# The first two attention inputs' low parts, and the third input's copy, moved ahead of the last closing steps of the stage before

## The chip, the cores and the metric

The kernel runs on one core of a Trainium2 chip. The metric is the device time of one execution in microseconds (us); three runs of the kernel before gave 753.44, 755.92 and 751.25 us, median 753.44 us. Five things work beside each other on the core and meet only in semaphores: TensorE (matrix products and transposes; PE in the profile, PEld for its weight loads), VectorE (DVE), ScalarE (ACT), GpSimd (POOL) and the DMA queues, here issued by SyncE (SP). Each engine takes its own instructions strictly in the order in which the program wrote them, so an instruction that waits holds up all that stand behind it on its engine.

## The reference, cut to what matters

A batch of 16 images with 64 channels and 16 x 16 = 256 places goes through six stages. The change lies at the seam between the first two, which are (shapes and helpers left out):

```python
# L0: linear attention over a group-normalised x, with a residual
xn  = rmsnorm(gn(x), g1)
q, k, v = split(w_qkv @ xn)                 # 4 heads of 32; 4 memory columns go ahead of k and v
q = softmax(q, over the 32) * 32 ** -0.5
k = softmax(k, over the places)
out = (context := k @ v.T).T @ q            # by head
x = x + rmsnorm(w_out @ out + b_out, g2)
# L1: plain attention over the 256 places, one head
qk = w_qk @ x ; q, k = qk[:32], qk[32:] ; v = w_v @ x
m  = softmax(q.T @ k / sqrt(32)) ;  x = gamma * (v @ m.T) + x
# then L2 attention, L2 mixture of experts, L3 attention, L3 mixture of experts, on tokens
t = t + L2_attn(ln(t)); t = t + L2_ffn(ln(t)); t = t + L3_attn(ln(t)); t = t + L3_ffn(ln(t))
```

## The kernel before, in words

All tokens stay in SBUF as `T`, 128 partitions x 32 blocks x 64 channels. L0, L1 and L3 work on pairs of images: eight pairs, `PAIRS = 8`, four token blocks each. A stage is a software pipeline: at step s, pair s enters, pair s-1 is in its middle and pair s-2 (in L1 also s-3) is closed. Each stage has one Python generator for each engine; a generator writes its instructions into that engine's stream and stops at marks (`yield s`, `yield s, "mo"`). The order of two stages on an engine is written out by hand in `build` (lines 231 to 401): `until(z, half)` runs the stage L0 (`z`) to the mark `half` = 8, `until(a, 0)` then runs L1 (`a`) to the end of its step 0, `finish(z)` writes the rest of L0. No scheduler changes that order. `walk` (line 106) writes the first `peel` and the last steps out one by one and the ones between as a hardware loop of two steps; marks exist only for steps written out.

L0 is `phase_first`. Its step s has on TensorE the k product (L534), the transposes of exp(k) (L543, L546), the output weights of pair s-2, `MO` (L553), the q and v products (L561), the context of pair s-1 (L572, L574), the transposes of q (L579) and the output of pair s-2 (L586). VectorE masks the context into `cx` (L744), scales `MO` into `mm` (L714), and closes a pair with four steps: `oo` (L749, adds the bias to the output in PSUM, which frees the PSUM), `os` (L753, squares), two on `oss` (L756, L758). GpSimd then does `orn`, `og`, `on` and the sum into `T` (L781 to L792), and between pairs makes low parts of weights (L768).

L1 is `phase_small_attention`, which L3 uses too. A product in it is made of a high and a low part of its operand. For pair s: GpSimd copies the pair's tokens twice side by side, `sa_xd` (L1058); TensorE transposes them, "XT" below (L914); ScalarE casts the result to the high part `sa_xh` (L970); VectorE subtracts that from it, which is the **low part** `sa_xl` (L1005). One step later TensorE makes q and k from both parts, "QK" below (L907, L908: four matmuls of 512 columns); ScalarE copies them (L965, L966); VectorE makes their low parts `sa_qh` (lower half) and `sa_kl` (L1008, L1010); TensorE makes v, "V" below (L935, L936: eight matmuls). Two steps later come the scores, "S" (L926, L927), VectorE's maximum (L997, L1001) and ScalarE's exponential (L978); three steps later the transposes of the probabilities, "PT" (L899), and the product with v (L947).

Waits that matter here: XT of pair 0 writes the PSUM bank that L0's k used, so all of L0's `kexp` must be done; QK of a pair waits for its `sa_xl` and for the `sa_kl` of the pair before; V writes the bank in which L0's `MO` and output stood, so it waits for all eight `oo`; XT of a pair waits for its `sa_xd`; and the copy of pair s waits for the `T` sums of L0 and for XT of pair s-1:

```python
def after_l0(pool, s):
    pool.wait_ge(s0["t1"], known(s, half - 1) + 1)   # known: s where it is a number, 7 in a loop
```

so a copy inside the hardware loop waits for all eight sums, and one that is written out for its own pair's alone.

Of the kernel before, what the change touches and what calls it, by code (L numbers as in the profile page):

```python
# [127 lines left out]
def finish(program):  # L128
    for _ in program:
        pass  # L130
# [25 lines left out]
def build(nc, x_feat, x_tok, weights, small, consts, vmem, out):  # L156
    ctx = ExitStack()
    with ctx:
# [72 lines left out]
        with nc.Block() as block:  # L231
            @block.tensor
            def _(pe):
                z, a, k, f, b, g = (x.tensor(pe) for x in (l0, l1, l2, f2, l3, f3))
                until(z, half)
                pe.wait_ge(s0["kexp"], half)
                until(a, 0)
                pe.wait_ge(s0["qsub"], half)
                pe.wait_ge(s0["vc"], half)
                pe.wait_ge(s0["c_in"], 32)  # L240
                pe.wait_ge(s0["w_lo"], 1)
                until(a, (1, "xt"))
                finish(z)
                pe.wait_ge(s0["oadd"], half)
                pe.wait_ge(s0["tkc"], half)
                pe.wait_ge(s0["ctxm"], half)
                pe.wait_ge(s0["tqc"], half)
                until(a, half)
                pe.wait_ge(sa["lo"], half)
                until(k, (0, 0))  # L250
                until(a, (half + 1, "s"))
                pe.wait_ge(s0["w_lo"], half + 1)
                pe.wait_ge(s0["w0"], 5)
                pe.wait_ge(sa["qklo"], half)
                until(k, (0, 2))
                until(a, (half + 2, "pt"))
                pe.wait_ge(sa["exp"], half)
                until(k, (0, 3))
                finish(a)
                pe.wait_ge(sa["ptc"], half)  # L260
                pe.wait_ge(sa["t"], half)
                pe.wait_ge(sa["vc"], half)

                until(k, (B, 0))
                pe.wait_ge(sk["kc"], B)
                pe.wait_ge(sk["v2c"], B)
                until(f, "x")
                until(k, (B, 2))
                until(f, "lg")
                until(k, (B + 1, 1))  # L270
                pe.wait_ge(cs["exp"][2], B)
                until(f, (0, 0))
                finish(k)
                pe.wait_ge(cs["exp"][3], B)
                pe.wait_ge(sk["gc"], B)
                pe.wait_ge(qs["qc"][1], B)
                pe.wait_ge(sk["t"], B)

                until(f, (NC - 1, 12))
                pe.wait_ge(ff["wtc"], NC)  # L280
                until(b, 0)
                until(f, (NC, 1))
                pe.wait_ge(ff["gelu"], NB * NC)
                until(b, (1, "xt"))
                finish(f)
                pe.wait_ge(ff["t"], NC)
                until(b, 1)
                pe.wait_ge(ff["part"], EP * NC)
                pe.wait_ge(ff["yb"], EP * NC)

                until(b, half)
                pe.wait_ge(sa["lo"], 2 * half)
                until(g, "x")
                until(b, (half + 1, "pt"))
                until(g, "lg")
                until(b, (half + 2, "pt"))
                pe.wait_ge(sa["qklo"], 2 * half)
                until(g, (0, 0))
                finish(b)
                pe.wait_ge(sa["exp"], 2 * half)  # L300
                pe.wait_ge(sa["ptc"], 2 * half)
                pe.wait_ge(sa["t"], 2 * half)
                finish(g)

            @block.scalar
            def _(act):
                z, a, k, f, b, g = (x.scalar(act) for x in (l0, l1, l2, f2, l3, f3))
                until(z, half)
                act.wait_ge(s0["c_in"], 32)
                until(a, 0)  # L310
                finish(z)
                until(a, half)
                until(k, (0, 0))
                until(a, half + 1)
                until(k, (0, 2))
                finish(a)
                until(k, (B, 0))
                until(f, "hi")
                until(k, (B + 1, 1))
                until(f, (0, 0))  # L320
                finish(k)
                until(f, (NC - 1, 13))
                until(b, 0)
                finish(f)
                until(b, half)
                until(g, "hi")
                finish(b)
                finish(g)

            @block.vector  # L330
            def _(dve):
                z, a, k, f, b, g = (x.vector(dve) for x in (l0, l1, l2, f2, l3, f3))
                until(z, half)
                until(a, 0)
                finish(z)
                until(a, half - 2)
                until(k, "norm")
                until(a, half)
                until(k, (0, 1))
                until(a, half + 1)  # L340
                until(k, (0, 2))
                finish(a)
                until(k, (B - 1, 0))
                until(f, "norm0")
                until(k, (B - 1, 3))
                until(f, "norm1")
                until(k, (B, 1))
                until(f, "lo")
                until(k, (B + 1, 0))
                until(f, "chosen")  # L350
                until(k, (B + 1, 1))
                until(f, "gates")
                finish(k)
                until(f, (NC - 2, 1))
                until(b, "norm")
                until(f, (NC - 1, 2))
                until(b, 0)
                until(f, (NC, 0))
                until(b, (1, "qk"))
                finish(f)  # L360
                until(b, half - 2)
                until(g, "norm0")
                until(b, half - 1)
                until(g, "norm1")
                until(b, half)
                until(g, "lo")
                until(b, (half + 1, "max"))
                until(g, "chosen")
                until(b, half + 1)
                until(g, "gates")  # L370
                finish(b)
                finish(g)

            @block.gpsimd
            def _(pool):
                z, a, k, f, b, g = (x.gpsimd(pool) for x in (l0, l1, l2, f2, l3, f3))
                until(z, half - 3)
                pool.wait_ge(s0["c_in"], 32)
                until(a, 0)
                until(z, half - 1)  # L380
                until(a, 1)
                finish(z)
                finish(a)
                until(k, (B - 1, 1))
                until(f, ("centred", 0))
                until(k, (B - 1, 2))
                until(f, ("half", 0))
                until(k, (B - 1, 3))
                until(f, "norm0")
                until(k, (B, 1))  # L390
                until(f, ("centred", 1))
                until(k, (B, 2))
                until(f, ("half", 1))
                until(k, (B, 3))
                until(f, "norm1")
                until(k, (B + 1, 0))
                until(f, "gap")
                finish(k)
                finish(f)
                finish(b)  # L400
                finish(g)

            @block.sync
            def _(sp):
                l0.sync(sp)
                f3.sync(sp)


def phase_first(nc, sb, sem, psum, T, w_hl, par, con, sel, vm, neg_half, euler, zero1, w_raw,
# [183 lines left out]
    def scalar(act):  # L593
# [13 lines left out]
        def step(s, p):  # L607
            q = 1 - p
            if live(s - 1, PAIRS):
                act.wait_ge(s_["tk"], s)  # L610
                need(act, s_["ctx"], s - 2)
                nc.scalar.copy(ekt[q][:, :], EKT)
                nc.scalar.copy(ekm[q][:, :], EKM).then_inc(s_["tkc"], 1)
            if live(s, PAIRS):
                act.wait_ge(s_["kmax"], 2 * s + 2)
                need(act, s_["tk"], s - 1)
# [21 lines left out]
    def vector(dve):  # L638
# [65 lines left out]
        def step(s, p):  # L704
# [7 lines left out]
            if live(s - 2, PAIRS):  # L712
                dve.wait_ge(s_["mo"], s - 1)
                nc.vector.scalar_tensor_tensor(out=mm[p][:, :, :], in0=MO.rearrange("p (u c) -> p u c", u=2), scalar=SCALE,  # L714
                                               in1=kz[p][:, 3, :].unsqueeze(2).to_broadcast([P, 2, C]),
                                               op0=ALU.mult, op1=ALU.mult).then_inc(s_["moc"], 1)
            if live(s - 1, PAIRS):
                dve.wait_ge(s_["qexp"], s)
                nc.vector.tensor_reduce(qz[:, :], heads(qs[q][:, :, :]), AX, ALU.add).then_inc(s_["qsum"], 1)
# [21 lines left out]
            if live(s - 1, PAIRS):  # L741
                dve.wait_ge(s_["ctx"], s)
                need(dve, s_["mo"], s - 2)
                nc.vector.tensor_tensor(cx[q][:, :, :], CX.rearrange("p (u m) -> p u m", u=2),  # L744
                                        cst("heads").unsqueeze(1).to_broadcast([P, 2, P]), ALU.mult).then_inc(s_["ctxm"], 1)
            if live(s - 2, PAIRS):
                dve.wait_ge(s_["ot"], s - 1)
                need(dve, s_["ogain"], s - 2)
# [119 lines left out]
def phase_small_attention(nc, tag, buf, bank, T, W, ident, neg_half, normed, bq, bk, bv, gain, scale, again, ready):  # L868
# [179 lines left out]
    def gpsimd(pool):  # L1048
        def step(s, p):
# [8 lines left out]
                    last = nc.gpsimd.tensor_copy(xd[p][:, :, j, :], T[:, ds(U * s, U), :])  # L1058
                last.then_inc(s_["xd"], 1)
            yield s  # L1060
        yield from walk(pool, 2, PAIRS, PAIRS, step)
    return Phase(tensor, scalar, vector, gpsimd)


# [725 lines left out]
```

## Time and profile before

| what | before |
|---|---|
| runs | 753.44, 755.92, 751.25 us, median 753.44 |
| profiled execution | 754.04 us, its span 752.2 us |
| busy share of the span | PE 93%, ACT 67%, DVE 64%, PEld 58%, POOL 28% |
| granted TensorE clock, mean | 0.966 |
| all DMA queues | 4.4% of 16 engines' span |

The times come from runs without the profiler, the rest from one profiled execution. The span goes from the first to the last instruction; 1.84 us of the execution lie around it. A granted clock of 1.00 is TensorE's full 2.4 GHz, 0.50 is 1.2 GHz.

### The profile page before, as it was taken

The numbers are of one execution on the slowest core, as the hardware profiler recorded it, in microseconds if no ns is written. First come the engines' busy times: TensorE is split into PE (matmuls) and PEld (weight loads), VectorE is DVE, ScalarE is ACT, GpSimd is POOL, SyncE is SP. The second block draws the span as 40 slices with busy tenths as digits, with TensorE's granted clock in tenths as the row PEclk, the third lists the DMA queues.
The fourth block names the chain that finished last, engine by engine and source line by source line (L and its number), as shares of the span: only waits on it lengthen the run. The fifth ranks groups of instructions, "written<-read, shape, count | busy, mean of one in ns | idle before, by whom it ended". The sixth has DMA issues, their size and how long they took to land.

```text
span 752.2 us, 14064 instructions
## 1 busy us (share of the span) xinstructions
PE 698.1 (93%) x4100; PEld 434.6 (58%) x4100; DVE 479.8 (64%) x1517; ACT 500.6 (67%) x1276; POOL 213.3 (28%) x381
## 2 busy tenths in 40 slices
PE   2699789989999999998999999997997999999997
PEld 1377679956666666655445554544887455455543
DVE  4589658868787787774555555546797455555543
ACT  1367447768888888876676666664665666666664
POOL 0138730033534435452222221133242111212200
PEclk9899959989999999999999999999999999999999
DMA  7600000000000000000000000000000000000000
GB/s 209 176 1 1 1 1 2 0 1 2 0 0 0 1 0 0 0 1 2 0 1 0 1 0 0 1 1 0 1 0 1 1 9 7 9 7 7 1 8 14
DMA packets 3398, 8.85 MB, mean 12 GB/s; under 512 B 404, under 2 KB 2840, under 8 KB 2968
## 3 DMA queue, kind: packets, MB, share of 16 engines
q1 hardware_dynamic: 3352, 8.29, 4.1%
q8 instruction: 22, 0.36, 0.2%
q14 instruction: 24, 0.20, 0.1%
HBM read 7.24 MB, written 1.05 MB: 11 GB/s over the span
## 4 chain that ended last, share of the span: by engine, by line
PE 81%; DVE 9%; ACT 4%; DMA 3%; issue 2%; SPq 1%; POOL 0%; ACTq 0%; DVEq 0%; POOLq 0%
PE psum L1440 17%; PE psum L1429 10%; PE psum L1129 9%; PE psum L1430 8%; PE psum L1142 8%; DMA w_raw<-weights 3%; PE psum L1424 2%; PE psum L1448 2%; PE psum L1116 2%; PE psum L899 2%; PE psum L947 2%; DVE sa_sm L997 2%; PE psum L572 1%; PE psum L1180 1%; PE psum L907 1%
## 5 line engine op out<-in xcount | busy, mean ns | idle before, releaser
L1509 ACT ACTIVATE ff_h<-psum,par 128x512 f32<-128x512 f32 x256 | 174.3, 688 | 107.4 <-PE psum L1430 105.8
L1440 PE MATMUL psum<-ff_h,par 128*64 128x512 f32 x512 | 138.4, 619 | 0.1
L1216 ACT ACTIVATE l_pr<-psum,l_nm 128x256 f32<-128x256 f32 x256 | 118.2, 480 | 17.6 <-DVE l_nm L1248 17.5
L1429 PE MATMUL psum<-ff_xh,w_hl 128*128 128x512 f32 x256 | 114.6, 448 | 1.7 <-DVE T L1027 1.2
L1430 PE MATMUL psum<-ff_xl,w_hl 128*128 128x512 f32 x256 | 101.5, 397 | 0.0
L1429 PEld LDWEIGHTS psum<-ff_xh,w_hl 128*128 128x128 f32 x256 | 48.4, 189 | 74.3 <-ACT ff_h L1509 66.0
L1606 DVE TENSOR_TENSOR ff_part<-psum,ff_yb 128x512 f32<-128x512 f32 x48 | 33.2, 691 | 91.1 <-ACT ff_yb L1499 90.7
L1245 DVE TENSOR_REDUCE l_sm<-psum 128x4 f32<-128x1024 f32 x64 | 78.2, 1222 | 20.3 <-PE psum L1129 19.3
L1129 PE MATMUL psum<-l_kk,l_qq 64*128 64x256 f32 x512 | 74.2, 409 | 2.0 <-ACT l_pr L1216 2.0
L1672 POOL TENSOR_TENSOR ff_ex<-euler,ff_dm 128x4 f32<-128x4 f32 x16 | 16.1, 1007 | 195.4 <-DVE ff_dm L1537 195.4
L1142 PE MATMUL psum<-l_pr,l_wz 128*64 128x256 f32 x512 | 69.3, 391 | 0.6 <-POOL l_wz L1307 0.6
L1307 POOL TENSOR_TENSOR l_wz<-par,l_rz 128x128 f32<-128x128 f32 x128 | 48.3, 398 | 61.5 <-DVE l_rz L1241 61.4
L1129 PEld LDWEIGHTS psum<-l_kk,l_qq 64*128 64x128 f32 x512 | 45.1, 189 | 19.3 <-issue 14.6
L1216 ACT ACTIVATION_READ_ACCUMULATOR l_pr<-psum,l_nm 128x1 f32 x256 | 54.3, 212 | 0.0
L1430 PEld LDWEIGHTS psum<-ff_xl,w_hl 128*128 128x128 f32 x256 | 48.7, 190 | 5.7
L1440 PEld LDWEIGHTS psum<-ff_h,par 128*64 128x64 f32 x512 | 25.4, 135 | 44.2 <-issue 40.3
L1142 PEld LDWEIGHTS psum<-l_pr,l_wz 128*64 128x64 f32 x512 | 31.3, 136 | 30.4 <-issue 21.2
L1499 ACT ACTIVATE ff_yb<-psum,par 128x512 f32<-128x512 f32 x64 | 43.5, 680 | 2.4 <-PE psum L1440 2.4
L1609 DVE TENSOR_TENSOR ff_acc<-ff_acc,ff_part 128x512 f32<-128x512 f32 x48 | 36.0, 750 | 1.6
L978 ACT ACTIVATE sa_pr<-psum,sa_nm 128x256 f32<-128x256 f32 x64 | 29.4, 471 | 8.8 <-DVE sa_nm L1001 8.8
L997 DVE TENSOR_REDUCE sa_sm<-psum 128x2 f32<-128x512 f32 x32 | 21.9, 686 | 16.6 <-PE psum L927 16.6
L947 PE MATMUL psum<-sa_vs,sa_pts 128*128 128x64 f32 x256 | 31.4, 276 | 0.9 <-DVE T L1027 0.9
(222 smaller groups left out, 1351.2 us busy)
## 6 DMA issues: line engine op xcount, KB each, us to landing
w_raw<-weights SPq DMA_DIRECT2D x2, 1508.0 KB, 16.4
par<-small SPq DMA_DIRECT2D x1, 1213.5 KB, 23.0
xf<-x_feat SPq DMA_DIRECT2D x8, 128.0 KB, 3.0
T<-x_tok SPq DMA_DIRECT2D x1, 1024.0 KB, 6.2
out<-T SPq DMA_DIRECT2D x8, 128.0 KB, 1.9
con<-consts SPq DMA_DIRECT2D x1, 292.0 KB, 19.8
con<-consts SPq DMA_DIRECT2D x1, 207.5 KB
w_raw<-weights SPq DMA_DIRECT2D x2, 96.0 KB
```

Source lines behind the costliest of these rows:

```text
L947: last = nc.tensor.matmul(O[:, i * C:(i + 1) * C], pts[:, u, t, a * P:(a + 1) * P], vs[q][:, u * TB + t, :], start=(t == 0), stop=(t == TB ...
L997: nc.vector.tensor_reduce(sm[:, ua], S[u].rearrange("p (a n) -> p a n", a=TB), AX, ALU.max)\
L1129: last = nc.tensor.matmul(unit(c % 2, par * TB + a), w, kk[bp][rows, :], start=True, stop=True)
L1142: last = nc.tensor.matmul(G[i][par * C:(par + 1) * C, :], wz[c][:, par, a, :], pr[c][:, par * TB + a, :], start=(half == 0 and a == 0), st ...
L1216: last = nc.scalar.activation(pr[c][:, u, :], unit(c % 2, u), ACT.Exp, bias=nm[c][:, u:u + 1], scale=SCALE, accum_out=z[c][:, u:u + 1])
L1245: nc.vector.tensor_reduce(sm[c][:, :], S_ALL[c % 2], AX, ALU.max).then_inc(s_["max"], 1)
L1307: last = nc.gpsimd.tensor_tensor(wz[c][:, par, :, :], wo4[:, :, c % 2, :], rz[c][:, par * TB:(par + 1) * TB].unsqueeze(2).to_broadcast([P, ...
L1429: nc.tensor.matmul(HP[i % 2], w, xh[p][:, :], start=True, stop=False)
L1430: nc.tensor.matmul(HP[i % 2], w, xl[p][:, :], start=False, stop=True).then_inc(s_["h"], 1)
L1440: nc.tensor.matmul(Y[g % 2][u * C:(u + 1) * C, :], w2[:, b * C:(b + 1) * C], f["h"][(2 * m + u) % 4][:, :], start=(m % HB == 0), stop=(m % ...
L1499: nc.scalar.activation(f["yb"][g % 2][:, :], Y[g % 2], ACT.Identity, bias=b2[:, g:g + 1]).then_inc(s_["yb"], 1)
L1509: nc.scalar.activation(f["h"][j % 4][:, :], HP[j % 2], ACT.Gelu, bias=b1[:, block_of(j):block_of(j) + 1]).then_inc(s_["gelu"], 1)
```

## The change

In the hand-written order of `build` some calls are moved or added, three marks are added to `phase_first` so that the order can stop there, and GpSimd's loop in `phase_small_attention` writes out four steps ahead of its hardware loop, not two (in L1 and in L3).

```diff
--- before.py
+++ after.py
@@ -232,8 +232,10 @@
             @block.tensor
             def _(pe):
                 z, a, k, f, b, g = (x.tensor(pe) for x in (l0, l1, l2, f2, l3, f3))
+                until(z, (half, "mo"))
+                pe.wait_ge(s0["kexp"], half)
+                until(a, (0, "xt"))
                 until(z, half)
-                pe.wait_ge(s0["kexp"], half)
                 until(a, 0)
                 pe.wait_ge(s0["qsub"], half)
                 pe.wait_ge(s0["vc"], half)
@@ -305,7 +307,7 @@
             @block.scalar
             def _(act):
                 z, a, k, f, b, g = (x.scalar(act) for x in (l0, l1, l2, f2, l3, f3))
-                until(z, half)
+                until(z, (half, "tkc"))
                 act.wait_ge(s0["c_in"], 32)
                 until(a, 0)
                 finish(z)
@@ -330,8 +332,10 @@
             @block.vector
             def _(dve):
                 z, a, k, f, b, g = (x.vector(dve) for x in (l0, l1, l2, f2, l3, f3))
-                until(z, half)
+                until(z, (half, "ctxm"))
                 until(a, 0)
+                until(z, (half + 1, "moc"))
+                until(a, (1, "qk"))
                 finish(z)
                 until(a, half - 2)
                 until(k, "norm")
@@ -379,6 +383,8 @@
                 until(a, 0)
                 until(z, half - 1)
                 until(a, 1)
+                until(z, half)
+                until(a, 2)
                 finish(z)
                 finish(a)
                 until(k, (B - 1, 1))
@@ -611,6 +617,7 @@
                 need(act, s_["ctx"], s - 2)
                 nc.scalar.copy(ekt[q][:, :], EKT)
                 nc.scalar.copy(ekm[q][:, :], EKM).then_inc(s_["tkc"], 1)
+                yield s, "tkc"
             if live(s, PAIRS):
                 act.wait_ge(s_["kmax"], 2 * s + 2)
                 need(act, s_["tk"], s - 1)
@@ -714,6 +721,7 @@
                 nc.vector.scalar_tensor_tensor(out=mm[p][:, :, :], in0=MO.rearrange("p (u c) -> p u c", u=2), scalar=SCALE,
                                                in1=kz[p][:, 3, :].unsqueeze(2).to_broadcast([P, 2, C]),
                                                op0=ALU.mult, op1=ALU.mult).then_inc(s_["moc"], 1)
+                yield s, "moc"
             if live(s - 1, PAIRS):
                 dve.wait_ge(s_["qexp"], s)
                 nc.vector.tensor_reduce(qz[:, :], heads(qs[q][:, :, :]), AX, ALU.add).then_inc(s_["qsum"], 1)
@@ -743,6 +751,7 @@
                 need(dve, s_["mo"], s - 2)
                 nc.vector.tensor_tensor(cx[q][:, :, :], CX.rearrange("p (u m) -> p u m", u=2),
                                         cst("heads").unsqueeze(1).to_broadcast([P, 2, P]), ALU.mult).then_inc(s_["ctxm"], 1)
+                yield s, "ctxm"
             if live(s - 2, PAIRS):
                 dve.wait_ge(s_["ot"], s - 1)
                 need(dve, s_["ogain"], s - 2)
@@ -1058,7 +1067,7 @@
                     last = nc.gpsimd.tensor_copy(xd[p][:, :, j, :], T[:, ds(U * s, U), :])
                 last.then_inc(s_["xd"], 1)
             yield s
-        yield from walk(pool, 2, PAIRS, PAIRS, step)
+        yield from walk(pool, 4, PAIRS, PAIRS, step)
     return Phase(tensor, scalar, vector, gpsimd)
```

What this makes of the order on three engines follows; the rows give line, operation, out<-in, shape and the semaphores waited for. The changed kernel's line numbers are 6 to 9 higher.

TensorE, from `MO` of pair 6 to XT of L1's pair 0, before (the last row is XT):

```order
L553 MATMUL psum<-par,cx 128x64 [waits l0_oadd,l0_moc,l0_ctxm]
L553 MATMUL psum<-par,cx 128x64
L572 MATMUL psum<-ekt,vv 128x128 [waits l0_vc,l0_tkc]
L572 MATMUL psum<-ekt,vv 128x128
L574 MATMUL psum<-ekm,vm 128x128
L572 MATMUL psum<-ekt,vv 128x128 x2
L574 MATMUL psum<-ekm,vm 128x128
L579 MATMUL psum<-con,qn 128x128 [waits l0_tqc,l0_qnorm]
L579 MATMUL psum<-con,qn 128x128 x3
L586 MATMUL psum<-mm,qt 128x64 [waits l0_oadd,l0_tqc,l0_moc]
L586 MATMUL psum<-mm,qt 128x64 x3
L914 MATMUL psum<-con,sa_xd 128x128 [waits sa_xd,l0_kexp]
```

and with the change:

```order
L559 MATMUL psum<-par,cx 128x64 [waits l0_oadd,l0_moc,l0_ctxm]
L559 MATMUL psum<-par,cx 128x64
L923 MATMUL psum<-con,sa_xd 128x128 [waits sa_xd,l0_kexp]
L923 MATMUL psum<-con,sa_xd 128x128 x3
L578 MATMUL psum<-ekt,vv 128x128 [waits l0_vc,l0_tkc]
L578 MATMUL psum<-ekt,vv 128x128
L580 MATMUL psum<-ekm,vm 128x128
L578 MATMUL psum<-ekt,vv 128x128 x2
L580 MATMUL psum<-ekm,vm 128x128
L585 MATMUL psum<-con,qn 128x128 [waits l0_tqc,l0_qnorm]
```

XT of pair 0 (`sa_xd`) now stands ahead of the context product of pair 7, not behind its output.

VectorE, from the end of the closing of pair 6, before:

```order
L758 TENSOR_SCALAR oss<-oss 128x4 [waits l0_osum]
L1005 TENSOR_TENSOR sa_xl<-psum,sa_xh 128x512 [waits sa_hi]
L714 SCALAR_TENSOR_TENSOR mm<-psum,kz 128x128 [waits l0_mo]
L749 TENSOR_TENSOR oo<-psum,par 128x256 [waits l0_ogain,l0_ot]
L753 TENSOR_TENSOR os_1<-oo 128x256 [waits l0_oadd]
L756 TENSOR_REDUCE oss<-os_1 128x4 [waits l0_osum]
L758 TENSOR_SCALAR oss<-oss 128x4 [waits l0_osum]
L762 CAST sel<-con 128x512 [waits c_in]
L1005 TENSOR_TENSOR sa_xl<-psum,sa_xh 128x512 [waits sa_hi]
L1008 SCALAR_TENSOR_TENSOR sa_qh<-psum,zero,sa_qh 64x512 [waits sa_qkhi]
L1010 SCALAR_TENSOR_TENSOR sa_kl<-psum,zero,sa_kh 128x512
L1035 COPY sa_vs<-psum 128x256 [waits sa_v]
```

and with the change, from `cx` of pair 7, which stands ahead of the closing of pair 6:

```order
L752 TENSOR_TENSOR cx<-psum,con 128x256 [waits l0_mo,l0_ctx]
L1014 TENSOR_TENSOR sa_xl<-psum,sa_xh 128x512 [waits sa_hi]
L758 TENSOR_TENSOR oo<-psum,par 128x256 [waits l0_ogain,l0_ot]
L762 TENSOR_TENSOR os_0<-oo 128x256 [waits l0_oadd]
L765 TENSOR_REDUCE oss<-os_0 128x4 [waits l0_osum]
L767 TENSOR_SCALAR oss<-oss 128x4 [waits l0_osum]
L721 SCALAR_TENSOR_TENSOR mm<-psum,kz 128x128 [waits l0_mo]
L1014 TENSOR_TENSOR sa_xl<-psum,sa_xh 128x512 [waits sa_hi]
L1017 SCALAR_TENSOR_TENSOR sa_qh<-psum,zero,sa_qh 64x512 [waits sa_qkhi]
L1019 SCALAR_TENSOR_TENSOR sa_kl<-psum,zero,sa_kh 128x512
L758 TENSOR_TENSOR oo<-psum,par 128x256 [waits l0_ogain,l0_ot]
L762 TENSOR_TENSOR os_1<-oo 128x256 [waits l0_oadd]
```

The low part `sa_xl` of pair 0 moved ahead of the four closing steps of pair 6, and that of pair 1 with `sa_qh` and `sa_kl` of pair 0 ahead of the four of pair 7 and of `sel`.

GpSimd, from the closing of pair 6, before:

```order
L781 TENSOR_TENSOR orn<-oss,neg_half 128x4 [waits l0_osum]
L782 TENSOR_TENSOR og<-oo,g2x 128x256
L787 TENSOR_TENSOR on<-og,orn 128x256 [waits l0_ogain,l0_orn]
L792 TENSOR_TENSOR T<-T,on 128x256 [waits l0_onorm]
L781 TENSOR_TENSOR orn<-oss,neg_half 128x4 [waits l0_osum]
L782 TENSOR_TENSOR og<-oo,g2x 128x256
L787 TENSOR_TENSOR on<-og,orn 128x256 [waits l0_ogain,l0_orn]
L792 TENSOR_TENSOR T<-T,on 128x256 [waits l0_onorm]
L112 UNCONDITIONAL_BRANCH
L112 ISA
L1058 ISA [waits l0_t1,sa_xt]
L1058 COPY sa_xd<-T 128x4x64 x2
```

and with the change:

```order
L790 TENSOR_TENSOR orn<-oss,neg_half 128x4 [waits l0_osum]
L791 TENSOR_TENSOR og<-oo,g2x 128x256
L796 TENSOR_TENSOR on<-og,orn 128x256 [waits l0_ogain,l0_orn]
L801 TENSOR_TENSOR T<-T,on 128x256 [waits l0_onorm]
L1067 COPY sa_xd<-T 128x4x64 [waits l0_t1,sa_xt]
L1067 COPY sa_xd<-T 128x4x64
L790 TENSOR_TENSOR orn<-oss,neg_half 128x4 [waits l0_osum]
L791 TENSOR_TENSOR og<-oo,g2x 128x256
L796 TENSOR_TENSOR on<-og,orn 128x256 [waits l0_ogain,l0_orn]
L801 TENSOR_TENSOR T<-T,on 128x256 [waits l0_onorm]
L1067 COPY sa_xd<-T 128x4x64 [waits l0_t1,sa_xt]
L1067 COPY sa_xd<-T 128x4x64
```

The copy of pair 2 left the loop and stands between the two closings; the copy of pair 3 is written out behind the second. On ScalarE one row moved: the cast `sa_xh` of pair 0 stands ahead of L0's last copy of the transposed q (`qt`, L627), not behind it. SyncE's order did not change.

## Rows read from the trace of the kernel before

**Rows 1.** Page, part 4: share of the span in the chain that ended last.

```profile
PE 81%; DVE 9%; ACT 4%; DMA 3%; issue 2%; SPq 1%; POOL 0%; ACTq 0%; DVEq 0%; POOLq 0%
```

**Rows 2.** Busy time by stretch: start:end, length, busy of each engine (count), clock, DMA.

```profile
70.00:80.00 10.00, 10.00 (x74) 7.92 (x70) 9.66 (x24) 6.79 (x23) 9.20 (x12) 1.00 0.01 2
80.00:90.60 10.60, 6.84 (x48) 5.63 (x48) 6.87 (x18) 3.82 (x9) 8.87 (x11) 1.00 0.00 1
90.60:111.00 20.40, 17.17 (x70) 15.32 (x69) 8.98 (x19) 8.14 (x19) 7.35 (x14) 0.50 0.00 1
111.00:120.00 9.00, 9.00 (x78) 8.79 (x77) 8.03 (x21) 6.55 (x21) 0.74 (x2) 1.00 0.00 1
568.50:582.00 13.50, 9.42 (x76) 8.43 (x75) 9.80 (x44) 7.20 (x19) 1.01 (x1) 1.00 0.00 0
582.20:592.20 10.00, 10.00 (x43) 5.53 (x42) 1.75 (x5) 6.45 (x10) 0.00 (x0) 0.83 0.01 2
```

**Rows 3.** Timeline 81 to 90 us: start, duration, engine, line, operation [idle before <-releaser].

```profile
81.17 0.56 PE L553 MATMUL psum<-par,cx 128*128 128x64 f32 x4
...
82.62 0.71 PE L572 MATMUL psum<-ekt,vv 128*128 128x128 f32 x4 [0.89 <-ACT ekm L613]
...
84.84 0.42 DVE L744 TENSOR_TENSOR cx<-psum,con 128x256 f32<-128x256 f32 x1 [1.04 <-PE psum L574]
...
85.22 1.00 PE L586 MATMUL psum<-mm,qt 128*128 128x64 f32 x8
...
86.06 0.61 PE L914 MATMUL psum<-con,sa_xd 128*128 128x128 f32 x4
86.27 0.42 DVE L749 TENSOR_TENSOR oo<-psum,par 128x256 f32<-128x256 f32 x1 [1.00 <-PE psum L586]
...
87.70 0.82 POOL L1058 COPY sa_xd<-T 128x256 f32<-128x256 f32 x2
...
89.32 0.47 PE L907 MATMUL psum<-sa_xh,w_hl 128*128 128x512 f32 x1 [2.65 <-DVE sa_xl L1005]
```

**Rows 4.** Timeline 91 to 100 us.

```profile
91.23 0.73 POOL L792 TENSOR_TENSOR T<-T,on 128x256 f32<-128x256 f32 x1
91.68 0.58 ACT L970 CAST sa_xh<-psum 128x512 fp32r<-128x512 f32 x1
91.88 0.29 DVE L714 SCALAR_TENSOR_TENSOR mm<-psum,kz 128x128 f32<-128x128 f32 x1 [2.71 <-PE psum L553]
...
94.23 0.42 DVE L749 TENSOR_TENSOR oo<-psum,par 128x256 f32<-128x256 f32 x1 [2.06 <-PE psum L586]
...
94.71 0.42 PE L935 MATMUL psum<-w_hl,sa_xh 128*128 128x64 f32 x1 [0.52 <-DVE oo L749]
...
97.50 0.75 DVE L1010 SCALAR_TENSOR_TENSOR sa_kl<-psum,zero,sa_kh 128x512 fp32r<-128x512 f32 x1
...
98.40 0.77 PE L907 MATMUL psum<-sa_xh,w_hl 128*128 128x512 f32 x1 [1.77 <-DVE sa_kl L1010]
...
99.49 1.42 POOL L1058 COPY sa_xd<-T 128x256 f32 x4 [0.25 <-POOL T L792]
```

**Rows 5.** Timeline 101 to 120 us.

```profile
101.05 0.56 PE L926 MATMUL psum<-sa_kh,sa_qh 128*128 128x256 f32 x1
...
105.21 1.97 PE L899 MATMUL psum<-con,sa_pr 128*128 128x128 f32 x8 [0.55 <-ACT sa_pr L978]
...
113.81 1.04 PE L899 MATMUL psum<-con,sa_pr 128*128 128x128 f32 x8
...
114.60 0.48 PE L907 MATMUL psum<-sa_xh,w_hl 128*128 128x512 f32 x1
...
115.96 0.36 PE L926 MATMUL psum<-sa_kh,sa_qh 128*128 128x256 f32 x1
...
119.63 1.09 PE L899 MATMUL psum<-con,sa_pr 128*128 128x128 f32 x8
```

**Rows 6.** Groups of TensorE instructions, 116.95 to 117.79 us: count | busy us, mean ns.

```profile
L935 PE MATMUL psum<-w_hl,sa_xh 128*128 128x64 f32 x4 | 0.9, 256 | 0.0
```

## Prediction

> **What bounds the kernel now.** I read first the chain that ended last: TensorE holds 81% of it, VectorE 9% [rows 1]. So time is won where TensorE waits, or where it runs below its full clock. The busy times by stretch [rows 2] show such a place: TensorE is busy 10.00 of 10.00 us from 70 to 80 us, but only 6.84 of 10.60 up to 90.6 us; then the granted clock is 0.50, half of the two levels, for the next 20.4 us, and from 111 us it is full again and the engine busy without a gap. That stretch is the seam from L0 to L1. Nothing but this chain feeds the later stages, and all loads are long done, so what the seam gives is kept to the end.
>
> The timeline [rows 3, 4] tells what TensorE waits for there. QK of pair 0 starts at 89.32 after an idle of 2.65, ended by `sa_xl`, which stood on VectorE behind the four closing steps of pair 6. V starts at 94.71, released by the last `oo`. QK of pair 1 starts at 98.40 after 1.77, released by `sa_kl`, which ends at 98.25 behind the closing of pair 7 and `sel`. The copy of pair 2 starts at 99.49 behind the last sum into `T`. These are the waits that the change touches.
>
> **The change part by part.** No operation is added or dropped; everything is a move. I walk the new order with the old durations, first as if the clock stayed full.
>
> *XT of pair 0* needs 0.61 [rows 3] and now comes after `MO`, which ends at 81.17 + 0.56 = 81.73. TensorE then waits until 82.62 for ScalarE, 0.89 of idle in the row, so XT fits and costs nothing. If ScalarE came at once, it would cost at most its 0.61. The cast behind it takes 0.58 [rows 4] and stands ahead of a copy that waits for TensorE until 85 us: nothing.
>
> *`sa_xl` of pair 0* stands after `cx`, which ends at 85.26; the next `oo` cannot start before 86.27 [rows 3], when the output of pair 6 is done. The 1.01 us between hold it: I take for it the 0.75 of `sa_kl` [rows 4]. So QK of pair 0 follows that output at 86.2, 3.1 us earlier.
>
> *XT of pair 1* does not move as far: it waits for GpSimd's copy, untouched here, which ends at 87.70 + 0.82 = 88.52 [rows 3]. That is the first wait that takes the old one's place, over 1 us. Then XT 0.61, `MO` 0.56, `mm` 0.29 [rows 3, 4] end one after the other at 89.1, 89.7 and 90.0; the old `mm` ended at 92.17. The output of pair 7 takes 1.00 [rows 3], to 91.05.
>
> *VectorE* does `sa_xl` of pair 1 and the low parts of q and k of pair 0 after `mm`: three times 0.75 = 2.25, to 92.25. This is the added wait: behind them stand `oo` of pair 7, 1.2 us later than it could, and V, which waits for it. Even so `oo` starts at 92.3 instead of 94.23, and V, 0.48 behind it as before, at 92.8 instead of 94.71: 1.9 us earlier.
>
> *QK of pair 1* now finds its low parts done and follows V at once: V keeps TensorE busy 0.9 at full clock [rows 6], so 93.7 instead of 98.40. *XT of pair 2* needs its copy: the sum into `T` of pair 6 ends at 91.96, two copies take half of 1.42 [rows 4], so about 92.7, in time. The closing of pair 7 on GpSimd waits for VectorE beyond that, so the copy inserted before it costs nothing; its sum ends 5.3 us after `oo` as before (99.49 less 94.23), at 97.6, and the copy of pair 3 after it is ready by 98.4, before its XT.
>
> *Scores and PT.* At full clock S starts 1.36 after QK and the next PT 3.67 after S [rows 5]: S at 95.1 (before: 101.05), PT of pair 0 at 98.8 (before: 105.21), 6.4 us earlier. The next PT came 8.60 later at half clock, and the one after that 5.82 later at full clock [rows 5]; with the latter 104.6 instead of 113.81, 9.2 us earlier. I take off 0.5, since the low parts for that step are no longer covered by slow transposes (bounds 0 and 0.75, one such operation): **8.7 us** if the clock never falls.
>
> *With a fall at about the old place.* Before it fell, TensorE had been busy 6.84 of 10.60; in the new order it still has gaps of about 1.3, 0.4 and 1.7 us between 87 and 92.8. With these, 80.5 to 92.8 us is some 0.70 busy. The loose stretch from 568.5 to 582 us was as loose, 9.42 of 13.50, kept the full clock all through and was followed by half clock; in the ten dense microseconds behind it the mean was 0.83, so the full clock came back after about a third of them [rows 2]. So a fall is likelier than not, and a short one. From 90.6 it makes the output of pair 7 slower, which VectorE's three steps cover; V takes 1.8, so QK of pair 1 comes at 94.6, S 2.65 later at 97.2, PT of pair 0 after 4.16 at 101.4 (all half-clock distances of rows 4 and 5): 3.9 us earlier than before. Now V, QK, XT and S stand in one dense run instead of being torn apart by a wait for VectorE, and dense running is what came before the rise at 111 us. If the full clock returns during S, PT comes at 97.2 + 3.67 = 100.9 and the next at 106.7 to 107.0: 6.9. If it returns with that PT, the next comes at 101.4 + 5.82 + 0.7, a slower start of the step: 107.9, 5.9. Middle: **6.4 us**.
>
> *The written-out loop steps* on GpSimd, in L1 and L3, run the same instructions with the same waits in L3; the engine is busy 0.74 of 9.00 in L1's full-clock stretch [rows 2]. Priced at 0; if that cover were gone, two copies of 0.71.
>
> The sum goes against the profiled execution: 754.04 less 6.4 is 747.6. The runs' median, 753.44, lies 0.60 below it, so the forecast is 747.0.
>
> **The rivals.**
>
> *A: the clock stays full in the seam.* 8.7 us, 744.7 against the median. For it: the longest idle before any matmul goes from 2.65 to about 1.7, and from 568.5 to 582 us a loose stretch kept its clock for 13.5 us, as long as this one would be. Against it: the fall behind that stretch. The Trainium skill, "TensorE: Matmul & The Clock Gate", section "Why this matters for your kernels", says that idle gaps between bursts of matmuls are what throws the clock back and that continuous work brings it up; by that rule, with the gaps shortened, the time is this rival's 744.7. The trace agrees in part: both loose stretches [rows 2] were followed by a fall, but one only after 13.5 us. Chance 0.30.
>
> *B: the fall comes and half clock lasts until the same piece of work as before,* the second PT. Then 3.9 is all: 749.5. For it: before, half clock outlasted 20.4 us in which TensorE was busy 17.17 [rows 2]. Against it: the wait that tore the dense work apart is gone. Chance 0.15.
>
> *C: the gain is hidden at V.* If `sa_kl` of pair 0 or the copy of pair 2 came late, QK of pair 1 would wait for it again and only the 1.9 of V would stay: 751.5. It takes ScalarE's copies of q and k or GpSimd's sum more than 1 us later than I put them, and neither has new work ahead of it. Chance 0.05.
>
> *D: slower.* Half clock, entered at 90.6, outlasts the old 20.4 us, because L1's steps at half clock, with waits in each, do not bring it back. From the 3.9 of B each further step at half clock takes 8.60 less 5.82 = 2.78; one leaves a gain of 1.1, two make it 1.7 slower than before: 755.1. It decides with the second extra step, and passes 1% with the fifth. Against it: at 111 us the same steps did bring it back. Chance 0.05.
>
> *That the change does not do what it says* I exclude for the order, which shows both low parts ahead of the closings and the third copy between them; the copy's wait names the sums of its own pair, not of all.
>
> **How the numbers follow.** Forecast 0.45 (747.0; own range 745.2 to 748.8, from 5.9 to 6.9 and the spread of the runs), A 0.30, B 0.15, C 0.05, D 0.05. The three runs of before spread 2.3 us to either side of their middle, and later falls of the clock move when everything shifts; I give each case about 1.5 us. The range 743.2 to 750.5 then leaves out about a tenth of A, a quarter of B, and C and D. A measurement can tell about 1% from no change, 7.5 us, which is 745.9: A lies beyond it in four of five, the forecast in three of ten, so faster 0.38; slower by over 1% needs D at its worst, 0.03; the rest, 0.59, is within 1%.
>
> **What would show it.** In the changed kernel's trace: XT of pair 0 between `MO` and the context product at about 82 us; QK of pair 0 at 86.2, released by TensorE's own order or `sa_xl`; XT of pair 1 at 88.5, released by GpSimd; V at 92.8, released by `oo`; QK of pair 1 right behind V with no wait; S at 95 (full) to 97 us (half). The granted clock of 86 to 112 us decides between forecast, A, B and D. I am wrong if QK of pair 0 still waits for VectorE, if V waits longer than before, if POOL's copy of pair 2 holds XT, or if a later seam gives back what this one gained.

## The result, and the profile after

The changed kernel took **750.78 us**, the median of 17 runs (748.89 to 755.36); the kernel before, run 17 times beside it, took 755.16 (751.25 to 760.75). The ratio is 0.9947, with a 95% interval of 0.9927 to 0.9966: the change gains half a per cent, 4.4 us, which is clear of no change but less than the 1% that counts as a difference here. The forecast was 747.0 and the range ended at 750.5. Two single runs of later experiments, of 1283 and 1611 us, are left out of the medians and ratios given with them.

The profiled execution took 752.07 us, only 1.97 less than the one of before. That is not the gain of the seam. `MO` of pair 6, the last matmul before the order changes, started at 83.73 instead of 81.17 [rows 3]: this execution reached the seam 2.56 later, and nothing ahead of the seam was changed. The seam itself gave back 4.52: the second PT started at 111.85, which is 28.12 after `MO`; before it was 32.64 [rows 5]. From that PT to the end of the program both executions took 638.4; the last section shows that other executions take up to 2.9 longer there. From here on I count from the start of `MO` of pair 6.

Chosen rows of the timeline of the kernel after, answering [rows 3 to 5]; columns as there:

```profile
83.73 0.56 PE L559 MATMUL psum<-par,cx 128*128 128x64 f32 x4
84.13 0.61 PE L923 MATMUL psum<-con,sa_xd 128*128 128x128 f32 x4
85.19 0.71 PE L578 MATMUL psum<-ekt,vv 128*128 128x128 f32 x4 [0.46 <-ACT ekm L619]
...
87.75 0.68 DVE L1014 TENSOR_TENSOR sa_xl<-psum,sa_xh 128x512 fp32r<-128x512 f32 x1
88.61 0.48 PE L916 MATMUL psum<-sa_xh,w_hl 128*128 128x512 f32 x1
...
91.17 0.66 PE L923 MATMUL psum<-con,sa_xd 128*128 128x128 f32 x4 [1.39 <-POOL sa_xd L1067]
92.25 0.29 DVE L721 SCALAR_TENSOR_TENSOR mm<-psum,kz 128x128 f32<-128x128 f32 x1 [1.08 <-PE psum L559]
94.64 0.41 DVE L758 TENSOR_TENSOR oo<-psum,par 128x256 f32<-128x256 f32 x1
95.11 0.30 PE L944 MATMUL psum<-w_hl,sa_xh 128*128 128x64 f32 x1 [1.40 <-DVE oo L758]
96.57 0.77 PE L916 MATMUL psum<-sa_xh,w_hl 128*128 128x512 f32 x1
99.13 0.56 PE L935 MATMUL psum<-sa_kh,sa_qh 128*128 128x256 f32 x1
103.29 1.97 PE L908 MATMUL psum<-con,sa_pr 128*128 128x128 f32 x8 [0.56 <-ACT sa_pr L987]
111.85 1.04 PE L908 MATMUL psum<-con,sa_pr 128*128 128x128 f32 x8
117.68 1.09 PE L908 MATMUL psum<-con,sa_pr 128*128 128x128 f32 x8
```

XT of pair 0 stands right behind `MO`. QK of pair 0 (88.61) waits for nothing. XT of pair 1 waits for GpSimd's copy, V for `oo`, and QK of pair 1 (96.57) follows V without a wait. The 2.65 and the 1.77 of idle of before are gone; a 1.39 and a 1.40 stand in their place. PT of pair 0 still takes 1.97, the length at half clock, and the distance from it to the next PT is 8.56, as it was before (8.60).

The busy times by stretch say the same from the side of the clock; columns as in [rows 2]:

```profile
83.73:95.40 11.67, 8.04 (x57) 6.52 (x55) 8.84 (x21) 4.33 (x8) 9.84 (x13) 1.00 0.00 1
95.40:109.10 13.70, 13.14 (x55) 12.02 (x55) 5.96 (x14) 6.49 (x16) 5.28 (x10) 0.50 0.01 1
109.10:111.84 2.74, 2.74 (x26) 2.74 (x26) 2.62 (x7) 1.94 (x8) 0.00 (x0) 1.00 0.00 0
```

The clock fell once, at 95.4, and was half for 13.7 us, during which TensorE worked almost without a pause (13.14 us). Before it was half for 20.4 us [rows 2]. In the chain that ended last (page, part 4), TensorE's share goes from 81% [rows 1] to 78% and VectorE's from 9% to 10%:

```profile
PE 78%; DVE 10%; ACT 3%; DMA 3%; issue 3%; SPq 1%; POOL 1%; DVEq 0%; ACTq 0%; POOLq 0%
```

### The profile page after: what moved, and what is told of

Same layout as the page of the kernel before. It is cut to its first block, busy times and chain, and to the rows that moved or that the text cites. A ratio compares the mean times of both kernels' runs of the same rounds, so it can differ in the third digit from the quotient of the medians.

```text
span 750.2 us, 14053 instructions
## 1 busy us (share of the span) xinstructions
PE 697.5 (93%) x4100; PEld 433.4 (58%) x4100; DVE 480.0 (64%) x1517; ACT 501.2 (67%) x1276; POOL 213.3 (28%) x381
## 4 chain that ended last, share of the span: by engine, by line
PE 78%; DVE 10%; ACT 3%; DMA 3%; issue 3%; SPq 1%; POOL 1%; DVEq 0%; ACTq 0%; POOLq 0%
PE psum L1449 17%; PE psum L1438 10%; PE psum L1138 9%; PE psum L1439 8%; PE psum L1151 8%; DMA w_raw<-weights 3%; PE psum L1433 2%; PE psum L1457 2%; PE psum L1125 2%; PE psum L908 2%; PE psum L956 2%; DVE sa_sm L1006 2%; PE psum L1189 1%; PE psum L1196 1%; PE psum L1410 1%
```

## Experiments

**Theory 1**: the walk of the instructions was right and what is missing is clock: the half clock lasted longer than forecast. **Theory 2**: the new waits (VectorE's three steps ahead of `oo`, the copy ahead of XT of pair 1) ate it. Eight kernels were run, the first four on one chip and the other four on another; the runs of before shared by the first four have a median of 756.60 (28 runs), those shared by the other four 754.47 (24 runs). Each ratio is the one recorded with its interval; the quotient of the two medians differs from it by up to 0.0014.

**The changed kernel with dummy matmuls.** 27 matmuls of 320 columns go into PSUM columns that nobody reads, at the places where TensorE waits. They change no output.

```diff
+                until(a, (1, "qk"))
+                keep_warm(bank[1], 9)
...
+                until(z, (half + 1, "mo"))
+                keep_warm(bank[1], 2)
                 finish(z)
+                keep_warm(bank[1], 8)
...
+                until(a, 2)
+                keep_warm(bank[4], 8)
```

> The changed kernel plus 27 extra matmuls (320 columns each, into PSUM nobody reads) in TensorE's idle stretches of the seam: 9 behind QK of pair 0, 2 ahead of and 8 behind the output of pair 7, 8 behind V of pair 1. Theory 1 (what is missing of the forecast went into half clock, 13.65 us of it, 95.43 to 109.09 us): the clock stays full through the seam, PT to PT is 5.8 to 6.3 us instead of 8.56, S about 1 us and the second PT about 4 us earlier against MO than in the changed kernel; about 8.5 us under before, ratio to before about 0.989. Theory 2 (it went into the new waits: XT of pair 1 for GpSimd 1.39, V for oo 1.40): the fillers only stand in those waits, the time is that of the changed kernel, ratio 0.994 to 0.996.

Measured: 747.50, ratio 0.9866 (0.9833 to 0.9898). From `MO` to the second PT:

```profile
84.78:108.50 23.72, 22.37 (x161) 19.69 (x160) 17.39 (x39) 12.82 (x32) 15.16 (x23) 1.00 0.00 1
```

The granted clock is 1.00 all through, and the second PT comes 23.72 after `MO`. The walk at full clock had put it at 23.4, or 23.9 with the half microsecond taken off. So the walk holds, and the new order and the held clock together give **8.9 us** against before. Against the changed kernel that is 4.4, by clock alone, since V starts at the same distance from `MO` in both (11.39 and 11.38) and all of the difference comes behind it: theory 1. The interval lies below those of before and of the change (0.9927 to 0.9966), though the two were not run side by side.

**The kernel before with dummy matmuls.** The same in the old order (40 of them).

```diff
+                keep_warm(bank[1], 16)
...
+                until(z, (half + 1, "mo"))
+                keep_warm(bank[1], 2)
                 finish(z)
+                keep_warm(bank[1], 2)
...
+                until(a, 1)
+                keep_warm(bank[1], 12)
+                until(a, 2)
+                keep_warm(bank[4], 8)
```

> The kernel before plus 40 such extra matmuls: 16 behind XT of pair 0, 2 ahead of and 2 behind the output of pair 7, 12 behind V of pair 0, 8 behind V of pair 1. Theory 1: half clock alone costs the old seam about 4 to 5 us (8.60 against 5.82 from PT to PT, and about 1 us each in V, QK and S), so 4 to 5 us under before, ratio about 0.994, with all of the old waits for VectorE still there. Theory 2: no difference to before, ratio 0.998 to 1.002.

Measured: 751.51, ratio 0.9931 (0.9905 to 0.9957).

```profile
84.47:112.45 27.98, 24.71 (x174) 21.59 (x173) 17.22 (x39) 12.85 (x32) 15.27 (x23) 1.00 0.00 1
```

```profile
100.28 0.47 PE L920 MATMUL psum<-sa_xh,w_hl 128*128 128x512 f32 x1 [0.77 <-DVE sa_kl L1023]
102.17 0.66 PE L927 MATMUL psum<-con,sa_xd 128*128 128x128 f32 x4 [0.73 <-POOL sa_xd L1071]
```

At full clock the old order needs 27.98, 4.65 less than it had. Its waits for VectorE and GpSimd remain, the dummies only cover them. The 8.9 us divide in two ways: 4.5 for the change as it ran, with its shorter half clock, and 4.4 for holding the clock behind it; or 4.65 for holding the clock in the old order and 27.98 less 23.72 = 4.3 for the new order, at full clock on both sides. In time the old order with its clock held (0.9931) is no different from the change (0.9947); the intervals overlap.

**The first part alone**: XT, `sa_xl` and the cast of pair 0 early, the rest as before.

```diff
-                until(z, (half + 1, "moc"))
-                until(a, (1, "qk"))
                 finish(z)
...
-                until(z, half)
-                until(a, 2)
                 finish(z)
...
-        yield from walk(pool, 4, PAIRS, PAIRS, step)
+        yield from walk(pool, 2, PAIRS, PAIRS, step)
```

> Only the first part of the change: XT of pair 0 ahead of the context product, its cast ahead of qt, its sa_xl ahead of the closing of pair 6. The other low parts and GpSimd as before. By the walk through the queues: QK of pair 0 3.1 us earlier against MO, XT of pair 1 1.7, oo of pair 7 and V 3.1 (oo no longer behind three low parts), QK of pair 1 3.2, XT of pair 2 then waits for its copy behind the last sum, S 3.4. Theory 1: half clock lasts about as long as before, gain 3 us, ratio 0.996. Theory 2: the same 3 us; the parts differ from the whole by the 1.4 us of the second part.

Measured: 752.11, ratio 0.995 (0.9924 to 0.9975); the second PT at 29.43, 3.2 us earlier, S at 17.47, 2.4 earlier. Against the expectation, half clock did not last as long as before: it came twice, some 13.6 us in all (before 20.4), and is part of the 3.2. QK of pair 1 waits again, here for 1.78:

```profile
96.46 0.76 PE L912 MATMUL psum<-sa_xh,w_hl 128*128 128x512 f32 x1 [1.78 <-DVE sa_kl L1015]
```

**The second part alone**: `sa_xl` of pair 1 and the low parts of q and k of pair 0 ahead of the closing of pair 7; XT of pair 0 and GpSimd's copies as before. The edit on VectorE, against the kernel before:

```diff
                 until(z, half)
                 until(a, 0)
+                until(z, (half + 1, "moc"))
+                until(a, (1, "qk"))
                 finish(z)
```

> Only the second VectorE part: sa_xl of pair 1 and the low parts of q and k of pair 0 ahead of the closing of pair 7. By the walk: oo of pair 7 and V 0.3 us later, QK of pair 1 1.7 us earlier, but XT of pair 2 still waits for its copy behind the last sum into T, at the old time or 0.3 later; so S as before or 0.3 later, ratio 0.999 to 1.002. If the waits for VectorE alone bound the seam (theory 2), the 1.7 us of QK would be kept, ratio 0.998.

Measured: 755.66, ratio 0.9999 (0.997 to 1.0028); the second PT at 32.72, where it was. The wait has only moved: QK of pair 1 now follows V, and XT of pair 2 behind it waits for GpSimd, whose copy still stands behind the sum into `T` of pair 7. S came at 20.99, 1.1 later than before, where at most 0.3 had been expected; the clock fell twice here too, but at 87.7 and 94.5, for some 17 us in all, so this trace is not a plain comparison of the order.

```profile
99.02 1.42 POOL L1063 COPY sa_xd<-T 128x256 f32 x4 [0.25 <-POOL T L797]
99.81 1.11 PE L919 MATMUL psum<-con,sa_xd 128*128 128x128 f32 x4 [2.01 <-POOL sa_xd L1063]
```

**The second part with the copy moved as well**: as above, but GpSimd keeps the change's `until(z, half)`, `until(a, 2)` and its four written-out steps.

> The second VectorE part together with GpSimd's four written-out copies, without the first part. Walk: V 0.3 us later than before as in the second part alone, QK of pair 1 at 16.2 us after MO of pair 6 (before 17.23), XT of pair 2 now at about 18 instead of waiting for the copy at 20.2, S at about 18.7 (before 19.88): 1.2 us gained, ratio 0.998. If the copy does not matter, S at 20.9 as in the second part alone, ratio 1.000.

Measured: the wait at XT of pair 2 is gone, S starts at 18.41 and the second PT at 29.96, 2.7 earlier. In time: 753.37, ratio 0.9997 (0.9965 to 1.0029). A gain of 2.7 (0.9964) lies just outside that interval, so the time does not confirm what the trace shows; the 1.2 us that the walk expected (0.998) lies inside it. The trace has two reasons to gain less in time: only 1.5 of the 2.7 was there at S (18.41 against 19.88), with half clock for some 13.6 us in place of 20.4 behind it, and from the second PT to the end it took 640.6, 2.2 more than before. Whether the other executions did the same no trace shows.

**The changed kernel again**, unaltered.

> The changed kernel unaltered, for a second trace of it and for times beside the next three kernels. Ratio to before about 0.994. Theory 1: in this execution too the clock falls between 86 and 96 us and stays at half for 10 to 17 us; the second PT is 28 us after MO of pair 6 (28.11 in the first trace; 23.7 would be full clock, as with the extra matmuls).

Measured: 750.76, ratio 0.9952 (0.9931 to 0.9974), the same gain. But the clock took another course; busy times by stretch:

```profile
82.08:91.60 9.52, 7.30 (x52) 5.92 (x50) 6.74 (x18) 4.31 (x8) 7.96 (x10) 1.00 0.00 1
91.60:98.40 6.80, 5.66 (x24) 4.98 (x23) 3.55 (x8) 1.13 (x2) 5.46 (x10) 0.50 0.01 2
98.40:101.80 3.40, 1.73 (x16) 1.62 (x16) 2.88 (x6) 2.54 (x10) 0.95 (x3) 0.99 0.00 0
101.90:105.20 3.30, 3.30 (x13) 2.81 (x13) 1.08 (x2) 1.07 (x2) 0.00 (x0) 0.50 0.00 0
105.30:109.33 4.03, 4.03 (x38) 3.96 (x36) 2.91 (x6) 3.67 (x11) 0.74 (x2) 1.00 0.00 0
```

The full clock came back during S (98.4), as the forecast had it, and fell again just as PT of pair 0 began, after a wait of 1.67 for the softmax:

```profile
98.85 0.28 PE L935 MATMUL psum<-sa_kh,sa_qh 128*128 128x256 f32 x1
101.73 1.90 PE L908 MATMUL psum<-con,sa_pr 128*128 128x128 f32 x8 [1.67 <-ACT sa_pr L987]
109.33 1.09 PE L908 MATMUL psum<-con,sa_pr 128*128 128x128 f32 x8
```

That PT took 1.90 again and the next one came 7.60 after it, at 27.25: 5.4 us earlier than before. From there to the end this execution took 640.7, 2.3 more than the first one, so the seam's extra was not kept.

**Fewer waits.** GpSimd's copy of pair 1 goes ahead of its step on the weights' low parts, and `oo` of pair 7 between the two casts that theory 2 blames, so that V no longer stands behind all three.

```diff
+                until(a, (1, "ql"))
+                until(z, (half + 1, "oadd"))
                 until(a, (1, "qk"))
...
-                until(z, half - 1)
+                until(z, (half - 1, "t1"))
                 until(a, 1)
+                pool.wait_ge(sa["xd"], 2)
```

> The changed kernel with its two new waits shortened and no extra matmuls: GpSimd copies pair 1 ahead of the low part of weights, and VectorE does oo of pair 7 between the low parts of q and k of pair 0. XT of pair 1 at 5.9 us after MO of pair 6 (changed kernel 7.43), V at 10.0 (11.38). Theory 2 (the waits): 1.4 us under the changed kernel, ratio to before 0.992, second PT at 26.7. Theory 1: the same 1.4, and if the fuller seam keeps the full clock, up to 5.8 us under it, ratio 0.986 and second PT at 22.3.

Measured: 750.90, ratio 0.9942 (0.9908 to 0.9975). XT of pair 1 comes at 5.88 instead of 7.43, V at 10.56 instead of 11.37, the second PT at 26.61: 0.64 earlier than in the changed kernel of the same batch, 1.5 earlier than in the first trace. What the shortened waits were worth is small, and the time shows no gain. V came 0.56 later than I had expected: `mm` holds the output of pair 7, and `oo` waits a little for GpSimd.

```profile
90.96 1.49 PE L595 MATMUL psum<-mm,qt 128*128 128x64 f32 x8 [1.49 <-DVE mm L724]
92.68 0.43 DVE L761 TENSOR_TENSOR oo<-psum,par 128x256 f32<-128x256 f32 x1 [0.39 <-POOL og L795]
93.16 0.42 PE L949 MATMUL psum<-w_hl,sa_xh 128*128 128x64 f32 x1 [0.71 <-DVE oo L761]
```

**Fewer waits, with 20 dummy matmuls**: 2 ahead of and 10 behind the output of pair 7, 8 behind V of pair 1, none behind QK of pair 0.

> The same with 20 extra matmuls: 2 ahead of and 10 behind the output of pair 7, 8 behind V of pair 1. Theory 1: full clock through the seam and 1.4 us less waiting than the changed kernel with extra matmuls (second PT 23.72 after MO of pair 6): second PT at 22.3, ratio to before 0.985. Theory 2: no better than without the extra matmuls.

Measured: 747.52, ratio 0.9913 (0.9886 to 0.994).

```profile
88.75:112.18 23.43, 20.88 (x154) 18.68 (x153) 18.51 (x39) 12.73 (x32) 15.21 (x23) 1.00 0.00 1
34.00:52.00 18.00, 14.12 (x56) 9.61 (x56) 7.52 (x17) 11.54 (x36) 4.24 (x3) 0.53 0.04 14
```

The clock holds again. With it, the shortened waits are worth 23.72 less 23.43 = 0.29, not the 1.4 of the expectation (22.3). The second row is of this execution's head, where the clock was half from 34 to 51 us; `MO` started later here than in any other trace, at 88.75. The time is no better than that of the first version with dummies, the two intervals overlap.

## Why the prediction was right or wrong

**The bound and the place: right.** The seam gave 4.52 in the first trace, all of it kept to the end, and the time shows 4.4. That the two agree so closely is in part luck: in the second trace of the same kernel the seam gave 5.4, and later stretches took 2.3 of it back.

**The walk up to QK of pair 1: right to a third of a microsecond, but for the clock.** From the start of `MO`, as forecast and as traced: QK of pair 0 5.0 and 4.88; XT of pair 1 7.4 and 7.44; V 11.6 and 11.38; QK of pair 1 12.5 at full or 13.4 at half clock and 12.84. S, 13.9 or 16.0, came at 15.40. The waits named as late next (the copy for XT of pair 1, `oo` for V) are the ones that the trace has, 1.39 and 1.40 long. PT of pair 0 came at 19.56, forecast with a fall 19.7 to 20.2. Dummy matmuls held the clock, and the whole walk came out: second PT 23.72 against 23.4 to 23.9. Theory 2 explains little: what could be shortened of the new waits is worth 0.3 us at full clock and 0.6 against the changed kernel of the same batch, and the time shows nothing of it.

**The step that failed is the return of the full clock.** I had it return during S or with PT of pair 0, for 5.9 to 6.9 us. In the profiled execution it returned at 109.1, less than 3 us ahead of the second PT, and the distance of the two PTs was 8.56 instead of 5.8 to 6.5: the whole miss of the seam lies in this one term. That is the course of rival B, whose 3.9 is nearest to the 4.5 measured; its chance was 0.15. The fall itself came later than forecast, 11.7 after `MO` and not 9.4.

**Why it failed** shows in the two traces of one and the same kernel. My reason was that dense running brings the clock back, and quickly. In one execution TensorE ran 13.14 of 13.70 us and the clock stayed half all that time; in the other it had run 5.66 of 6.80 when the clock rose. So a long dense run did not by itself bring it back, and "a third of ten dense microseconds" was one sample of something that varies. The trace of before already spoke against the reason: from QK of pair 1 (98.40) to 111.00 TensorE was busy 12.05 of 12.60 us, all at half clock. The second thing that I had no term for is a second fall, just behind the wait between S and PT: 1.67 in the second trace, 0.55 in the kernel before, where it lies in the one long half-clock stretch. Three more kernels fell there again, at 101.8 to 104.4 us, the first part alone, the second with the copy, and the one with fewer waits. That this wait causes the second fall is argued: no run fills it alone. What makes one execution take the one course and the next the other is not settled. The seam's start differs between executions by up to 9 us (79.59 to 88.75), with the same instructions ahead of it. Second falls came on both chips, so the chip alone does not decide it.

**Rival A** is what the kernel would do with the clock held: 8.7 forecast, 8.9 in the trace with dummies, 9.1 in time by the medians (747.50 against 756.60) and 10.1 by the ratio. The Trainium skill, "TensorE: Matmul & The Clock Gate", section "Why this matters for your kernels", says that gaps throw the clock back and continuous work brings it up. The first half agrees with the runs in direction, in that filled gaps kept 1.00 where gaps of 1.4 us lost it; the row there names longer gaps than these, and the measurement decides. Of the second half, the 13.7 us at 0.50 with TensorE busy for 13.14 is the measurement to go by. Rivals C and D did not come: QK of pair 1 waits for nothing, and nothing outlasted the old 20.4 us.

**The start of the sum.** I went from a median of three runs, 753.44; seventeen runs put it at 755.16. From there 6.4 us would have given 748.8, and the gain of the trace, 4.52, gives 750.64, as measured (750.78). So the miss of 3.8 us has two parts: 1.9 in the clock's step and 1.7 in the starting point, with 0.2 left over.

**The parts.** At the second PT the first alone gave 3.2, the second alone nothing, the second with the copy 2.7, all of them 4.5 or 5.4. These hold different lengths of half clock (17, 13.6 and 10.2 us among them), so they are no clean prices of the moves. What the waits show is that the low parts pay only once the copy of pair 2 is ahead of the closing too: S at 20.99 without it, 18.41 with it.

## What to carry to other kernels

Walk a seam instruction by instruction for the order, but price the clock apart, as a term with bounds of its own: here half of the 8.9 us between the old order at half clock and the new one at full clock hung on it. Where a stretch has gaps that cannot be closed, try matmuls into unused PSUM columns to hold the clock: 27 of them took the ratio to before from 0.9947 to 0.9866, while shortening the two new waits showed no gain in time (0.9952 and 0.9942). And before a gain of half a per cent is sized, ask for enough runs of the kernel before; three of them were off by 1.7 us.

## What the runs showed of the hardware

The clock of one kernel differs from execution to execution, far from the change as well. From the second PT to the end the traces took either 638.1 to 638.4 us (before, after, and three of the experiments) or 640.6 to 641.3 (the other five), with the same instructions. In the two traces of the changed kernel the difference arises at two places: 0.9 us between 160 and 166 us, in L2's attention at the end of a half-clock stretch, and 1.3 between 517 and 523, in the seam from L2's mixture of experts to L3. Busy times by stretch at the second place, first of the kernel after, then of the second run of it ("the changed kernel again"):

```profile
514.00:518.00 4.00, 2.07 (x17) 1.94 (x17) 2.56 (x5) 0.37 (x1) 1.68 (x3) 1.00 0.00 0
518.00:522.00 4.00, 4.00 (x20) 3.65 (x19) 2.50 (x13) 1.74 (x3) 1.80 (x3) 0.59 0.00 0
```

```profile
514.00:518.00 4.00, 2.46 (x10) 2.37 (x11) 1.98 (x6) 0.00 (x0) 0.33 (x1) 0.61 0.00 0
518.00:522.00 4.00, 4.00 (x20) 3.60 (x18) 2.05 (x12) 1.74 (x3) 2.46 (x4) 0.54 0.00 0
```

The second one was at half clock there for some 6.8 us, the first for some 3.4, ending at about the same moment. So the stretches behind the change can differ by over 2 us with nothing changed in them: the two traces of this one kernel had one course each. The run's time goes roughly with the granted clock of the whole span: of the 17 runs of the changed kernel, the fastest, 748.89, had 0.975 and the slowest, 755.36, had 0.957, but 751.47 had 0.962.
